# A first pass with its last merge moved behind the next units, a projection fused tile by tile into self-attention, and one rounding pass less

### What does this kernel compute?

```python
x = x + cross_attention(layernorm(x), ctx)      # keys, values: ctx @ W.T + b; softmax; @ Wo.T + bo
x = x + self_attention(layernorm(x))            # layernorm again inside, times gamma plus beta, for q and k;
                                                # v from the once-normalised x; q, k divided by their norm;
                                                # 0.5 + 0.5*tanh((q.k - 0.27)*15), two sigmoid gates; @ w_o + b_o
x = x + feed_forward(layernorm(x))              # act_quant, ternary weights, depthwise convolution, silu,
                                                # act_quant(h) @ ternary w2
# act_quant(x): scale = 127 / max|x|; clip(round(x * scale), -128, 127) / scale
```

### What was edited?

In the first pass, VectorE makes the low keys ahead of the merges that are due in the same cycle; the tenth merge of a chunk and the merge of its direct maxima come in cycle 1 of the next chunk, behind the reductions of that chunk's cycles 0 and 1. The output projection of cross-attention runs in `project_self`: four tiles are projected first, one more with each later tile, and statistics, inverse roots and both normalisations go tile by tile. Low weights are all made by VectorE. In the feed-forward, the scaled block is not clipped ahead of the rounding: ScalarE adds the large number, and VectorE subtracts it and clips at 127 into bf16. Some buffers are shared, and waits for a projection's weights and bias move to SyncE at the end of the block before.

```diff
@@ project_context, GpSimd @@
-                        pool.wait_ge(merged, (i * 2 + s) * MERGES + MERGE_CREDIT)
+                        pool.wait_ge(merged, (i * 2 + s) * MERGES - 1 + MERGE_CREDIT)
@@ project_context, VectorE @@
+                    def close(c, s, fresh):
+                        merge(c, MERGES - 1, fresh)
+                        merge_direct(c, s, fresh)
+
                     def chunk(i, s, left, cb):
...
-                            while 2 * ready + 2 <= by_act(2 * y):
+                            if y == 1 and cb != 0:
+                                close(c - 1, 1 - s, cb == 1)
+                            if y % 4 == 3 and exists(left, 1):
+                                low_keys(i + s, 1 - s, y // 4)
+
+                            while 2 * ready + 2 <= by_act(2 * y + 2 if y % 8 == 3 else 2 * y):
                                 merge(c, ready, cb == 0)
                                 ready += 1
-                            if y % 4 == 3 and exists(left, 1):
-                                low_keys(i + s, 1 - s, y // 4)
-                            if y % 8 == 3:
-
-                                merge(c, ready, cb == 0)
-                                ready += 1
-                        merge_direct(c, s, cb == 0)
-                        while ready < MERGES:
-                            merge(c, ready, cb == 0)
-                            ready += 1
+                        assert ready == MERGES - 1
 
                     every_chunk(dve, b, chunk, 2, 2)
+                    close((b + 1) * NCH - 1, 1, False)
                     fold(b)
@@ project_self @@
+    AHEAD = 4
...
+        y_ps = m.ps("yps", [P, D])
+
+        y_banks = [y_ps] + p_ps + [y_ps] * (NT - AHEAD)
...
             @block.vector
...
+                def outputs(t):
+                    projection.vector(dve, t, y_banks[t])
+                    statistics(0, t, x_sb[:, t, :], x_done)
+
+                def once(t):
+                    if t >= NI:
+                        dve.wait_ge(turned, t - NI + 1)
+                    normalise(0, t, x_sb[:, t, :], xin[:, t % NI, :], xin_done)
+                    statistics(1, t, xin[:, t % NI, :], xin_done)
+
+                def twice(t):
+                    if t >= NO:
+                        dve.wait_ge(turned, t - NO + 1)
+                    normalise(1, t, xin[:, t % NI, :], xno[:, t % NO, :], xno_done)
...
+                outputs(0)
+                outputs(1)
+                once(0)
+                outputs(2)
+                once(1)
+                twice(0)
+                low_weights(0)
+                twice(1)
+                outputs(3)
+                once(2)
+                low_weights(1)
+                low_parts(0)
+                twice(2)
+                once(3)
+                low_weights(2)
+                twice(3)
+                for t in range(NT):
+                    if t + 1 < NT:
+                        low_parts(t + 1)
+                    if t + AHEAD < NT:
+                        outputs(t + AHEAD)
+                        once(t + AHEAD)
+                        twice(t + AHEAD)
 
             @block.tensor
             def _(pe):
+                def outputs(t):
+                    if t >= AHEAD:
+                        pe.wait_ge(x_done, t if t > AHEAD else 1)
+                    projection.tensor(pe, t, y_banks[t], source)
...
+                for t in range(AHEAD):
+                    outputs(t)
                 turn(0)
                 for t in range(NT):
                     if t + 1 < NT:
                         turn(t + 1)
+                    if t + AHEAD < NT:
+                        outputs(t + AHEAD)
                     pe.wait_ge(low_done, 2 * (t + 1))
@@ feed_forward, VectorE @@
-                for i in range(HT + 1):
-                    if i < HT:
-                        f = hs[:, i, :, :].rearrange("p b t -> p (b t)")
-                        dve.tensor_tensor(f, f, scale_all[:, :], ALU.mult).then_inc(mult_done, 1)
-                    if i:
-                        f = hs[:, i - 1, :, :].rearrange("p b t -> p (b t)")
-                        dve.wait_ge(mult_done, i)
-
-                        dve.tensor_scalar(f, f, 127.0, -128.0, ALU.min, ALU.max).then_inc(clipped, 1)
+                def quantised(i):
+
+                    dve.wait_ge(rounded, i + 1)
+                    if i >= 3:
+                        dve.wait_ge(y_step, i - 2)
+                    dve.tensor_scalar(hq[:, i % 3, :], hs[:, i, :, :].rearrange("p b t -> p (b t)"), MAGIC, 127.0,
+                                      ALU.subtract, ALU.min).then_inc(hq_done, 1)
+
+                for i in range(HT):
+                    f = hs[:, i, :, :].rearrange("p b t -> p (b t)")
+                    dve.tensor_tensor(f, f, scale_all[:, :], ALU.mult).then_inc(mult_done, 1)
+                    if i >= 2:
+                        quantised(i - 2)
+                quantised(HT - 2)
+                quantised(HT - 1)
@@ feed_forward, ScalarE @@
                 for i in range(HT):
                     f = hs[:, i, :, :].rearrange("p b t -> p (b t)")
-                    act.wait_ge(clipped, i + 1)
+                    act.wait_ge(mult_done, i + 1)
                     act.activation(f, f, ACT.Identity, bias=magic[:, 0:1]).then_inc(rounded, 1)
-                    act.wait_ge(rounded, i + 1)
-                    if i >= 3:
-                        act.wait_ge(y_step, i - 2)
-                    act.activation(hq[:, i % 3, :], f, ACT.Identity, bias=magic[:, 1:2]).then_inc(hq_done, 1)
```

More of the change, by code:

```diff
@@ L669, in _ @@
                 every_group(sp, group)
+                projection.prepared(sp)
             @block.gpsimd
@@ L934, with __init__, prepare @@
 class Projection:
[L937 to L942, removed]
+    def __init__(self, x_sb, w, bias_sb):
+        self.x, self.w, self.bias_sb = x_sb, w, bias_sb
+    def prepare(self, m, wT, bias):
+        self.wT, self.bias = wT, bias
+        self.w_loaded, self.bias_loaded, self.x_biased = m.sem("w_loaded"), m.sem("bias_loaded"), m.sem("x_biased")
     def load(self, sp):
@@ L951, in add_bias, with prepared, begin @@
             pool.tensor_tensor(self.x[:, t, :], self.x[:, t, :], self.bias_sb[:, :], ALU.add).then_inc(self.x_biased, 1)
+    def prepared(self, sp):
+        sp.wait_ge(self.w_loaded, 16)
+        sp.wait_ge(self.x_biased, NT)
+    def begin(self, m):
+        self.y_done, self.x_done = m.sem("y_done"), m.sem("x_done")
     def tensor(self, pe, t, y, source):
         b, q = divmod(t, TPS)
-        if t == 0:
-            pe.wait_ge(self.w_loaded, 16)
         for g in range(G):
@@ L963, in vector @@
         dve.wait_ge(self.y_done, t + 1)
-        dve.wait_ge(self.x_biased, t + 1)
         dve.tensor_tensor(self.x[:, t, :], y[:, :], self.x[:, t, :], ALU.add).then_inc(self.x_done, 1)
@@ L984, in _, with project_self @@
                     projection.tensor(pe, t, y_ps[t % 2], source)
-def project_self(nc, x_sb, ident, w_q, w_k, w_v, gammaT, betaT, q_sb, k_sb, v_sb):
+def project_self(nc, x_sb, ident, projection, source, w_q, w_k, w_v, gammaT, betaT, q_sb, k_sb, v_sb):
     PASSES = ((0, 0), (1, 0), (0, 1))
+    AHEAD = 4
     with ExitStack() as ctx:
@@ L999, in project_self @@
         xg = m.sb("xg", [P, 2, KQ, P])
-        stats = m.sb("stats", [P, NT, 6])
+        stats = [m.sb(f"stats{i}", [P, NT, 6]) for i in range(2)]
         mv = [m.sb(f"mv{i}", [P, NT, 2]) for i in range(2)]
         rstd = [m.sb(f"rstd{i}", [P, NT]) for i in range(2)]
-        half = m.sb("half", [P, NT])
-        xin = m.sb("xin", [P, NT, D])
-        xno = m.sb("xno", [P, NT, D])
+        half = m.sb("half", [P, 1])
+        NI, NO = AHEAD, AHEAD - 1
+        xin = m.sb("xin", [P, NI, D])
+        xno = m.sb("xno", [P, NO, D])
         xT = [m.sb(f"xT{i}", [P, 2, 2, KQ, P], F32R) for i in range(2)]
@@ L1011, in project_self @@
         wl_done = [m.sem(f"wl_done{i}") for i in range(3)]
-        stats_done, mv_done, root_step, rstd_done = m.sem("stats_done"), m.sem("mv_done"), m.sem("root_step"), m.sem("rstd_done")
-        xin_done, xno_done = m.sem("xin_done"), m.sem("xno_done")
+        stats_done = [m.sem(f"stats_done{i}") for i in range(2)]
+        mv_done = [m.sem(f"mv_done{i}") for i in range(2)]
+        rstd_done = [m.sem(f"rstd_done{i}") for i in range(2)]
+        root_step, xin_done, xno_done = m.sem("root_step"), m.sem("xin_done"), m.sem("xno_done")
         scaled, turned, high_done, low_done = m.sem("scaled"), m.sem("turned"), m.sem("high_done"), m.sem("low_done")
         p_done, p_copied = m.sem("p_done"), m.sem("p_copied")
-        def low_weights(eng, i):
-            eng.wait_ge(wh_done, i + 1)
-            eng.tensor_tensor(wl[i][:, :, :], w[i], wh[i][:, :, :].bitcast(F32), ALU.subtract).then_inc(wl_done[i], 1)
+        x_done = projection.x_done
         with nc.Block() as block:
@@ L1023, in _ @@
             def _(sp):
-                for s, columns in ((gam, gammaT), (bet, betaT)):
```

(91 more changed lines are left out.)

### What does the profiler show before the change?

The page is one execution under the profiler, slowest core; times in us unless marked ns, Lnnn a source line. Parts: engine busy times, 40 slices in busy tenths (PEclk is TensorE's granted clock), DMA queues, the critical chain, the costliest instruction groups (busy, mean ns, idle before and its releaser), DMA issues. The chain is left out here.

```text
span 2666.4 us, 37316 instructions
## 1 busy us (share of the span) xinstructions
PE 2425.0 (91%) x12553; PEld 1180.7 (44%) x12553; DVE 2240.9 (84%) x1747; ACT 2033.9 (76%) x2263; POOL 252.9 (9%) x234
## 2 busy tenths in 40 slices
PE   6999999979999976999999999999999995949695
PEld 3655555545555532333333333333333332733272
DVE  3799999999999997889998988999898995170486
ACT  2788888868888874888878888888888881438376
POOL 1122122222212204000000000000000001001000
PEclk9999999989999987999999999999999997979898
DMA  4343343324334226554565545554544441048000
GB/s 181 119 166 120 131 162 130 132 106 162 122 130 165 106 95 171 134 127 115 125 171 120 125 114 123 120 129 110 133 116 116 119 97 48 1 150 186 1 1 32
DMA packets 153380, 313.87 MB, mean 118 GB/s; under 512 B 15296, under 2 KB 15552, under 8 KB 151744
## 3 DMA queue, kind: packets, MB, share of 16 engines
q1 hardware_dynamic: 151728, 304.46, 39.7%
q0 software_dynamic: 1568, 8.39, 0.9%
HBM read 197.32 MB, written 115.47 MB: 117 GB/s over the span
## 5 line engine op out<-in xcount | busy, mean ns | idle before, releaser
L806 ACT ACTIVATE a_pr<-a_sps 128x1024 f32<-128x1024 f32 x1024 | 992.5, 1024 | 178.6 <-PE a_sps L699 145.3
L851 DVE TENSOR_TENSOR a_total<-a_pr,a_total 128x2048 f32<-128x2048 f32 x440 | 1014.4, 2305 | 91.1 <-ACT a_pr L806 47.8
L383 ACT ACTIVATE c_copied<-c_sps 128x1024 bf16<-128x1024 f32 x640 | 635.6, 1024 | 160.6 <-PE c_sps L442 146.8
L699 PE MATMUL a_sps<-a_qs,a_ks 98*128 98x512 f32 x2048 | 617.7, 423 | 29.7 <-DMA a_ks<-keys_low 16.6
L699 PEld LDWEIGHTS a_sps<-a_qs,a_ks 98*128 98x128 f32 x2048 | 346.2, 189 | 508.8 <-ACT a_pr L806 437.3
L712 PE MATMUL a_ops<-a_pr,a_v 128*32 128x512 f32 x4096 | 548.1, 607 | 0.1
L480 DVE TENSOR_REDUCE c_direct<-c_sps 128x2 f32<-128x1024 f32 x384 | 459.4, 1216 | 22.7 <-PE c_sps L442 21.8
L489 DVE TENSOR_TENSOR c_top<-c_copied,c_top 128x2048 bf16<-128x2048 bf16 x300 | 363.9, 1214 | 0.7 <-ACT c_copied L383 0.7
L416 PE MATMUL c_pps<-context_parts,context_wk 128*128 128x512 f32 x1152 | 336.0, 419 | 19.4 <-DVE c_kl L474 13.4
L422 PE MATMUL c_pps<-context_wv,context_parts 128*128 128x512 f32 x1152 | 336.1, 419 | 0.0
L442 PE MATMUL c_sps<-c_kh,context_qh 32*128 32x512 f32 x2048 | 292.3, 503 | 28.3 <-DVE c_direct L480 24.8
(11 more groups left out here) (199 smaller groups left out, 1401.1 us busy)
## 6 DMA issues: line engine op xcount, KB each, us to landing
a_ks<-keys_high SPq DMA_DIRECT2D x256, 256.0 KB, 3.9
keys_high<-c_kh SPq DMA_DIRECT2D x32, 1024.0 KB, 4.4
keys_low<-c_kl SPq DMA_DIRECT2D x32, 1024.0 KB, 6.7
values<-c_vs SPq DMA_DIRECT2D x32, 1024.0 KB, 8.1
a_ks<-keys_low SPq DMA_DIRECT2D x128, 256.0 KB, 4.6
a_v<-values SPq DMA_DIRECT2D x128, 256.0 KB, 2.7
context_cx<-in_context SPq DMA_DIRECT2D x32, 768.0 KB, 4.2
a_qs<-queries_high SPq DMA_DIRECT2D x16, 256.0 KB
```

The source lines that it names most:

```text
L383: act.activation(copied[:, a // 2 % 2, a % 2, :], s_ps[SLOTS[s * NS + n]][:, :, :].rearrange("p e k -> p (e k)"), ACT.Copy).then_inc(s_cop ...
L699: last = pe.matmul(s_ps[SLOTS[u]][:, e, :], ks[:, s, j, t * P:(t + 1) * P], qs[:, r, j, :], start=True, stop=True)
L806: act.activation(pr[:, u % NP, :, :], s_ps[SLOTS[u]][:, :, :], ACT.Exp).then_inc(exp_done, 1)
L851: dve.tensor_tensor(to, unit, to, ALU.add).then_inc(summed, 2)
```

### How fast was the old version?

| what | value |
|---|---|
| median of 3 runs | 2674.23 us |
| the profiled execution | 2668.2 us |
| its span in the profile | 2666.4 us |
| granted TensorE clock over the span | 0.958 |
| busy: PE, DVE, ACT | 2425.0, 2240.9, 2033.9 us |
| first and last merge of the direct maxima in the first pass | 132.8 and 996.2 us |
| output projection: start, busy PE | 2207.78 us, 30.5 us |
| first transposition of `project_self` | 2255.12 us |
| second product of the feed-forward: start, busy PE | 2623.23 us, 31.4 us |

### What was expected?

Each stage had its own bound; in the first pass VectorE and TensorE were both nearly full. Gains of 9, 22 and 6 us made 37, with the clock perhaps 40: 2635 us, range 2615 to 2655.

### Faster or slower?

The kernel now needs 0.67% less time.

The changed kernel took 2656.51 us (median of 4 runs, 2655.85 to 2657.46) against 2674.31 us before: a ratio of 0.9933, 95% interval 0.9921 to 0.9946. That is 17.8 us faster, where 39 were forecast, and 1.5 us above the forecast range.

What follows compares the result with a forecast made beforehand.

Steps and rivals of the forecast that it cites:

- the clock: Self-attention's projections: a higher granted clock after a shorter gap may bring a few us more, the sum going from 37 to perhaps 40.
- The step that failed: First pass: late merge lets the next chunk's reductions free their banks sooner; counted with the low keys as 9 us.
- The mechanism named for the other side: First pass: postponed merge holds ScalarE's copy buffer, delaying copy and scores; 1.5 us in 32 chunks, 48 us; slower at 0.04.
- The low keys ahead of the merges: First pass: should take away TensorE's late wait, 25.0 us in 600; counted with the late merge as 9 us.
- The other two parts: Self-attention's projections, four tiles first: 26 us idle, 4 left exposed, 22 gained; feed-forward, one ScalarE pass moved to VectorE: 6 us.
- the pace that was forecast: Feed-forward's second product: from 36.5 to about 30.1 us with one pass moved into VectorE's second operation, TensorE near that; 6 us.

### Why was the prediction wrong?

The forecast of 2635 us was a sum of gains: 9 us in the first pass, 22 in the projections of self-attention, 6 in the feed-forward, and 2 or 3 for the clock. The measured time was 2656.51 us, 17.8 us faster than before in place of 39.

**The step that failed** was the one on the first pass, "the late merge should let the next chunk's reductions free their banks sooner", counted with the low keys as a gain of 9 us. TensorE waited longer for banks, not shorter: in 600 us of the pass its loads for the scores waited 54.3 us for reductions and copies to free them, where they had waited 48.0, and 39.1 with the late merge undone. The pass became 15.0 us longer. The main cause of the smaller gain is the late merge: with a chunk's last merge put back to the chunk's end, GpSimd's wait for it put back with it, and nothing else undone, the kernel took 2639.08 us, 17.4 us less than with the late merge and 4 us from the forecast.

The traces show where the time went. VectorE is nearly full in this pass, about 27.9 us of work in a chunk of 28.3. At the chunk's end the last merge needed no new scores; it was done while TensorE made the next chunk's first ones. Moved behind the second reduction, it left VectorE waiting for scores, 0.64 and 0.43 us in every second chunk and 0.51 us in the others, and still had to be done, later. VectorE's idle time per chunk is 0.87 us with the late merge and 0.34 without, its work 27.97 us in both; 0.53 us in 32 chunks are 17 us. The reasoning looked at when score banks come free, and not at what a nearly full engine would do in the meantime.

**The mechanism named for the other side was there, mis-sized.** The prediction saw that the postponed merge would hold ScalarE's copy buffer, and priced it at 1.5 us a chunk, 48 us. (Its 2685 us are the forecast sum plus 48, so they still count the first pass's gain of 9 us.) ScalarE did wait 1.50 us for the merge in the trace, but TensorE's scores stood only 0.17 us behind that copy. With four pairs of copy buffers in place of two the kernel took 2648.38 us: 8.1 us came back, about half of the loss, 0.25 us a chunk. What went in that trace is VectorE's wait of 0.51 us in every second chunk. The other 9.3 us are explained only in part. Every second chunk still begins with waits of 0.64 and 0.43 us, and TensorE's waits for the low keys are back, 20.9 us in 600 in place of 8.3. That filling VectorE's waits would have brought the 9.3 us back is not shown: with the merge one cycle earlier, behind the first reduction, VectorE's waits fell nearly as low as without the late merge (3.8 and 3.6 us in 300), but the merge of the direct maxima then ran against GpSimd's casts and took 0.48 us in place of 0.17, and the kernel took 2651.93 us.

**The low keys ahead of the merges** did what was forecast of them, and are worth little. TensorE's waits for them went from 25.0 to 8.3 us in 600. With a chunk's last merge at its old place, they made the first pass end 2.4 us earlier, and the time went from 2643.36 to 2639.08 us. With the late merge they made it end 1.1 us earlier, but the kernel took 2656.51 us with them and 2654.45 without. The second pass, the same in all these kernels, took 1209.5 to 1215.5 us in their traces, so a few us of the whole time can't be put down to the low keys. VectorE's work grew by 0.1 us a chunk with them: 28 of the 300 merges now start while GpSimd is still at a piece of the context, and take 1.47 in place of 1.21 us.

**The other two parts came out near their size.** With the whole first pass put back as it was, they took the kernel to 2643.36 us: 30.8 us, where 22 and 6 were counted, and 2 or 3 for the clock. In the traces the stretch from the output projection to the normalisation of heads is 26.6 us shorter. Most of it is TensorE's idle 16.8 and 9.4 us, which became 2.3 and 0.0; so 2 and not 4 us stayed exposed. Some is the clock: from 2255 us to the normalisation of heads the granted clock was 1.00 (the level of 2.4 GHz throughout) where it had been 0.91, and the 64 transpositions took 9.6 us in place of 11.4. The feed-forward's last stretch is 6.4 us shorter, but not by the pace that was forecast. VectorE's two operations, 19.3 and 11.0 us, were to set it in place of ScalarE's two passes; in the trace they begin a block every 1.74 us, and TensorE, which works for 29.60 us without a stop, 1.85 us a block, sets it. The two are so near each other that the forecast of 6 us held all the same.

### What carries over to other kernels?

Where an engine that works in the order of its program is nearly full, ask of each of its instructions whether it needs the newest result of another engine. Those that don't are what fills its waits; moving one behind instructions that do need it makes the wait idle and adds the work afterwards. Count the engine's idle time and the length of its own instructions per iteration, before and after the move. The two add up to the iteration, so they say which of them the move has changed; the cause has to be shown by putting the move back alone.

### What did the runs show of the hardware?

A merge of two SBUF tiles on VectorE is held up by a GpSimd instruction that started before it. In the kernel before none of the 300 merges starts while GpSimd is at a piece of the context, and none took over 1227 ns. In the changed kernel, and in the one with the low keys first and the late merge undone, 28 of 300 do: these took 1461 to 1480 ns, and of the others again none over 1227. The timeline of the kernel with the late merge undone shows both engines, GpSimd's piece first:

```profile
643.35 1.28 POOL L125 TENSOR_TENSOR context_parts<-context_cx,context_parts 128x512 fp32r<-128x512 f32 x1 [5.02 <-DVE c_top L489]
```

```profile
644.25 1.47 DVE L489 TENSOR_TENSOR c_top<-c_copied,c_top 128x2048 bf16<-128x2048 bf16 x1
```

The merge starts 0.38 us before the piece ends at 644.63 and lasts 0.26 us longer than others. It goes the other way too: in the kernel with the late merge one cycle earlier, two casts of GpSimd that start within a merge took 2.33 us, where they take 1.17 in the kernel before, and the merge kept its length:

```profile
636.55 1.21 DVE L489 TENSOR_TENSOR c_top<-c_copied,c_top 128x2048 bf16<-128x2048 bf16 x1
```

```profile
636.56 2.33 POOL L120 CAST context_parts<-context_cx 128x512 fp32r<-128x512 f32 x2
```

The Trainium skill, "SBUF — State Buffer", section "Who interferes with whom", says that a VectorE instruction with two SBUF inputs contends with a GpSimd instruction that reads SBUF, and that the order of issue decides which of the two is blocked. These rows agree: the one that started first kept its length (1.28 and 1.21 us), and the other took longer. How the ports are held can't be read from them.
